# Layer 0 of a four-layer fusion kernel: the spline bases of all batches on ScalarE and VectorE instead of partly on GpSimd

**Profiler page.** The page is one execution under the profiler, slowest core; times in us unless marked ns, Lnnn a source line. Parts: engine busy times, 40 slices in busy tenths (PEclk is TensorE's granted clock), DMA queues, the critical chain, the costliest instruction groups (busy, mean ns, idle before and its releaser), DMA issues. The chain is left out here.

```text
span 2731.3 us, 56742 instructions
## 1 busy us (share of the span) xinstructions
PE 2594.1 (95%) x19818; PEld 1973.6 (72%) x19818; DVE 1547.9 (57%) x4169; ACT 1302.5 (48%) x3618; POOL 643.4 (24%) x626
## 2 busy tenths in 40 slices
PE   5999988999999999989899998999998999989998
PEld 4777765666666666656677766999996777768887
DVE  4787875655555555536788774323325888842222
ACT  4777752343433444331577763333335777732222
POOL 0666661000000000000444431222221111113332
PEclk9999999999999999999999998999999999999999
DMA  4000002000000000010000006999992000069896
GB/s 123 20 18 18 13 1 112 14 13 7 13 7 13 7 13 7 1 35 1 21 19 25 19 7 241 326 326 330 328 326 69 25 19 24 7 221 306 307 311 224
DMA packets 91811, 267.57 MB, mean 98 GB/s; under 512 B 25068, under 2 KB 50804, under 8 KB 77268
## 3 DMA queue, kind: packets, MB, share of 16 engines
q1 hardware_dynamic: 74356, 242.53, 25.6%
q0 software_dynamic: 13632, 18.62, 3.2%
q10 hardware_dynamic: 3616, 3.67, 0.4%
HBM read 248.13 MB, written 16.65 MB: 97 GB/s over the span
## 5 line engine op out<-in xcount | busy, mean ns | idle before, releaser
L1056 PEld LDWEIGHTS a_full_ps<-ident,a_probs 112*125 112x125 f32 x2688 | 367.6, 190 | 141.3 <-issue 71.8
L2130 PEld LDWEIGHTS m_banks<-m_x_inT,m_w 128*128 128x128 f32 x3824 | 435.1, 192 | 15.2 <-issue 13.1
L2130 PE MATMUL m_banks<-m_x_inT,m_w 128*128 128x128 f32 x3824 | 442.2, 276 | 1.4 <-ACT m_x_inT L2201 0.9
L1222 ACT ACTIVATE a_probs<-a_masked,a_negmax 112x375 f32<-112x375 f32 x512 | 305.9, 599 | 272.1 <-DVE a_negmax L1486 272.0
L1056 PE MATMUL a_full_ps<-ident,a_probs 112*125 112x112 f32 x2688 | 412.6, 280 | 18.3 <-DVE a_pT L1512 10.1
L1512 DVE COPY a_pT<-a_full_ps 125x448 f32<-125x448 f32 x448 | 276.4, 621 | 215.4 <-PE a_full_ps L1056 210.4
L956 PE MATMUL a_full_ps<-attention_room 128*125 128x256 f32 (+1 forms) x960 | 333.1, 473 | 8.8 <-ACT a_qT L1212 3.0
L948 PE MATMUL a_full_ps<-attention_room 128*128 128x375 f32 x896 | 321.2, 487 | 11.4 <-PEq L1973 8.6
L1486 DVE CUSTOM_DVE_ANT_0 a_masked<-a_sc_ps,a_mask_add 112x375 f32<-112x375 f32 x512 | 249.6, 544 | 26.2 <-PE a_sc_ps L1043 25.2
L1222 ACT ACTIVATE a_probs<-a_sc_ps,a_negmax 112x375 f32<-112x375 f32 x384 | 216.9, 576 | 85.6 <-DVE a_negmax L1492 85.4
L1043 PE MATMUL a_sc_ps<-a_kT,a_qT 32*112 32x375 f32 (+1 forms) x1792 | 241.9, 514 | 4.9 <-ACT a_probs L1222 3.6
(11 more groups left out here) (252 smaller groups left out, 3456.2 us busy)
## 6 DMA issues: line engine op xcount, KB each, us to landing
m_w<-in_L2f_w SPq DMA_DIRECT2D x105, 1024.0 KB, 7.0
m_w<-in_L3f_w SPq DMA_DIRECT2D x72, 768.0 KB, 4.9
attention_room<-in_ctxT SPq DMA_DIRECT2D x64, 375.0 KB, 3.1
m_w<-in_L3f_w SPq DMA_DIRECT2D x36, 640.0 KB
m_b<-in_L2f_b SPq DMA_DIRECT2D x35, 128.0 KB, 8.2
p_rows<-normed SPq DMA_DIRECT2D x16, 224.0 KB, 6.3
attention_room<-in_L0x_spline_wT SPq DMA_DIRECT2D x1, 2048.0 KB, 10.3
net_room<-in_L1f_w SPq DMA_DIRECT2D x2, 1024.0 KB
```

The source lines that it names most:

```text
L1056: mm = pe.transpose(full_ps[0:KT, bank_at(("turn", i, k), b), (j % 4) * S:(j % 4 + 1) * S], probs[:, i % 2, a, t * KT:(t + 1) * KT], ident ...
L1222: act.activation(probs[:, i % 2, a, 0:SK], src, ACT.Exp, bias=negmax[:, m:m + 1], scale=-1.0 if mask else 1.0, accum_out=rowsum[:, par, n: ...
L2130: mm = pe.matmul(ab_ps[:, (par * FC + f) % RING, i * SLOTS:(i + 1) * SLOTS], w[:, par, c, f * P:(f + 1) * P], x_inT[:, c, :], start=(c == ...
```

**Old kernel.**

| | before |
|---|---|
| time, median of 3 runs | 2735.88 us (2735.77 to 2736.48) |
| the profiled execution: its own time / span of the trace | 2733.11 us / 2731.3 us |
| busy over the span: TensorE / VectorE / ScalarE / GpSimd | 95% / 57% / 48% / 24% |
| 100 to 140 us (layer 0, steady): TensorE / VectorE / ScalarE / GpSimd busy | 39.32 / 31.45 / 31.19 / 26.31 us of 40, clock 1.00 |
| 300 to 340 us (the same) | 38.39 / 31.52 / 31.57 / 26.30 us, clock 1.00 |
| 340 to 380 us (end of the steady part) | 34.99 / 27.09 / 24.76 / 24.76 us, clock 0.95 |
| 380 to 420 us (last batches beside the tree) | 27.72 / 30.77 / 16.52 / 25.08 us, clock 0.84 |
| 420 to 460 us (tree) | 36.86 / 23.04 / 9.15 / 2.44 us, clock 1.00 |
| `update` of x by VectorE (L1528) begins at | 241.92 us, and five batches later at 353.40 us: 22.3 us a batch |
| GpSimd, 128 x 896: square L824 / cube L829 / sum L838 | 1702 / 2136 / 2140 ns each, 32 of each |
| ScalarE, 128 x 896: L1243 / L1253 / L1261 | 943 / 950 / 943 ns each |

**Computes.**

```python
def _L0_xattn_ref(x, ctx, ...):                      # 8 heads of 32
    q = x @ wq.T + bq
    attn = softmax(q_h @ k_h.T * d ** -0.5)
    out = layernorm(q + attn @ v, ln_g, ln_b)
    return kan_linear(out)

def kan_linear(x):
    base = silu(x) @ base_w.T
    splines = b_splines(x, grid)                     # 8 cubic bases for each of 256 elements
    return base + splines @ (spline_w * spline_scaler).T
x = x + tanh(g_xattn[0]) * _L0_xattn_ref(layernorm(x), ctx, ...)
x = x + tanh(g_ffn[0]) * _L0_ffn_ref(layernorm(x), ...)   # a tree of 8 levels of routers
```

**Change tried.** GpSimd no longer takes part in the bases. ScalarE makes both squares as well, one half of a batch after the other (`hats`); VectorE makes both cubes and their sum (`cubes`, `add_bases`). GpSimd keeps the powers for the norms and the bias rows of the tree. The sigmoid in silu is ScalarE's Sigmoid for the last two batches, and Tanh as before for the others. In `kan_last` the products, the hats and the walks of the tree are in another order.

```diff
@@ GpSimd
 def kan_body(t, par):
-    if exists(t - 2):
-        for c in range(DC):
-            square(t - 2, c)
-            cube(t - 2, c)
-    if exists(t - 2):
-        add_bases(t - 2, 0)
     if exists(t - 1):
         kan_early(t - 1)
-    if exists(t - 2):
-        add_bases(t - 2, 1)
...
 def kan_last():
     kan_body(LAST, LAST % 2)
-    square(LAST - 1, 0)
     kan_early(LAST)
-    cube(LAST - 1, 0)
     net_rows(LAST - 2)
-    square(LAST - 1, 1)
-    cube(LAST - 1, 1)
-    add_bases(LAST - 1, 0)
-    add_bases(LAST - 1, 1)
-    square(LAST, 0)
-    cube(LAST, 0)
-    square(LAST, 1)
-    cube(LAST, 1)
+    tree.add_bias(pool, 6)
     net_rows(LAST - 1)
-    add_bases(LAST, 0)
-    add_bases(LAST, 1)
-    tree.add_bias(pool, 6)
     net_rows(LAST)
     tree.add_bias(pool, 7)
@@ TensorE, kan_splines
-    pe.wait_ge(s_kp.sem, s_kp.at(b, KAN_BASES[c]))
+    pe.wait_ge(s_built.sem, s_built.at(b, c * BUILT + BUILT_BASES))
@@ TensorE, kan_last
     tree.multiplied(pe, 1)
+    run_use(("kan",), LAST + 1, 1 - par)
+    kan_splines(LAST - 1, 0)
     tree.route(pe, 1)
     tree.turn_x(pe, 2)
-    run_use(("kan",), LAST + 1, 1 - par)
-    kan_splines(LAST - 1, 0)
+    kan_splines(LAST - 1, 1)
     tree.turn_leaves(pe, 0)
     tree.route(pe, 2)
     tree.turn_x(pe, 3)
-    kan_splines(LAST - 1, 1)
+    run_use(("kan",), LAST + 2, par)
+    kan_splines(LAST, 0)
     tree.output(pe, 0)
     tree.turn_leaves(pe, 1)
     tree.route(pe, 3)
     tree.turn_x(pe, 4)
-    run_use(("kan",), LAST + 2, par)
-    kan_splines(LAST, 0)
+    kan_splines(LAST, 1)
     tree.output(pe, 1)
     tree.turn_leaves(pe, 2)
     tree.route(pe, 4)
     tree.turn_x(pe, 5)
-    kan_splines(LAST, 1)
@@ ScalarE
 def bend_over(b):
     act.wait_ge(s_k1.sem, s_k1.at(b, KAN_LNT))
-    act.activation(bend[:], lnT[:], ACT.Tanh, scale=0.5).then_inc(s_ka1.sem, 1)
+    if b < LAST - 1:
+        act.activation(bend[:], lnT[:], ACT.Tanh, scale=0.5).then_inc(s_ka1.sem, 1)
+    else:
+        act.activation(bend[:], lnT[:], ACT.Sigmoid).then_inc(s_ka1.sem, 1)
+def hats(b, c):
+    hat = lambda k: (s_hats.sem, s_hats.at(b, c * HATS + k))
+    act.wait_ge(s_ka1.sem, s_ka1.at(b, KAN_ABS[c]))
+    if has(b, 1):
+        act.wait_ge(s_built.sem, s_built.at(b - 1, c * BUILT + BUILT_BASES))
+    act.activation(near2[:, c], dist[:, c], ACT.Relu, scale=-1.0, bias=2.0).then_inc(s_hats.sem, 1)
+    act.wait_ge(*hat(0))
+    act.activation(sq2[:, c], near2[:, c], ACT.Square).then_inc(s_hats.sem, 1)
+    act.activation(near1[:, c], dist[:, c], ACT.Relu, scale=-1.0, bias=1.0).then_inc(s_hats.sem, 1)
+    act.wait_ge(*hat(HAT_NEAR1))
+    act.activation(sq1[:, c], near1[:, c], ACT.Square).then_inc(s_hats.sem, 1)
@@ ScalarE, kan_body
     for c in range(DC):
         absolute(t - 1, c)
-        near_two(t - 1, c)
-    for c in range(DC):
-        near_one(t - 1, c)
-        square(t - 1, c)
+        hats(t - 1, c)
@@ VectorE
+def cubes(b, c):
+    dve.wait_ge(s_hats.sem, s_hats.at(b, c * HATS + HAT_SQ2))
+    dve.tensor_tensor(near2[:, c], sq2[:, c], near2[:, c], ALU.mult).then_inc(s_built.sem, 1)
+    dve.wait_ge(s_hats.sem, s_hats.at(b, c * HATS + HAT_SQ1))
+    dve.scalar_tensor_tensor(out=near1[:, c], in0=sq1[:, c], scalar=-4.0,
+                             in1=near1[:, c], op0=ALU.mult, op1=ALU.mult).then_inc(s_built.sem, 1)
+def add_bases(b, c):
+    dve.wait_ge(s_built.sem, s_built.at(b, c * BUILT + BUILT_CUBE1))
+    if has(b, 1):
+        dve.wait_ge(s_out.sem, s_out.at(b - 1))
+    dve.tensor_tensor(bases[:, c], near2[:, c], near1[:, c], ALU.add).then_inc(s_built.sem, 1)
@@ VectorE, kan_body
     for group in ahead(t, par, 0):
         row_max(*group)
     if exists(t - 2):
-        kan_cube(t - 2, 0)
+        cubes(t - 2, 0)
     if exists(t):
         copy_turn(t, 0, 1)
...
     if exists(t - 1):
         kan_variance(t - 1, 1 - par)
     if exists(t - 2):
-        kan_cube(t - 2, 1)
+        add_bases(t - 2, 0)
+        cubes(t - 2, 1)
+        add_bases(t - 2, 1)
         kan_silu(t - 2)
@@ VectorE, kan_last (the same replacement for LAST - 2 at its head)
     kan_variance(LAST, par)
+    cubes(LAST - 1, 0)
     kan_update(LAST - 2)
+    add_bases(LAST - 1, 0)
+    kan_early(LAST, par, 1)
+    kan_silu(LAST - 1)
+    cubes(LAST - 1, 1)
+    add_bases(LAST - 1, 1)
+    kan_early(LAST, par, 2)
     norm_net.apply(dve, LAST - 3, LAST - 3)
     net_settle(LAST - 2)
-    kan_early(LAST, par, 1)
-    kan_cube(LAST - 1, 0)
-    kan_cube(LAST - 1, 1)
-    kan_silu(LAST - 1)
-    kan_early(LAST, par, 2)
+    tree.walk(dve, 0)
     norm_net.apply(dve, LAST - 2, LAST - 2)
-    tree.walk(dve, 0)
-    tree.walk(dve, 1)
-    kan_update(LAST - 1)
-    net_settle(LAST - 1)
-    tree.update(dve, 0)
-    tree.walk(dve, 2)
-    kan_cube(LAST, 0)
-    kan_cube(LAST, 1)
-    kan_silu(LAST)
-    norm_net.apply(dve, LAST - 1, LAST - 1)
-    tree.update(dve, 1)
+    cubes(LAST, 0)
+    kan_update(LAST - 1)
+    add_bases(LAST, 0)
+    net_settle(LAST - 1)
+    tree.walk(dve, 1)
+    kan_silu(LAST)
+    cubes(LAST, 1)
+    add_bases(LAST, 1)
+    norm_net.apply(dve, LAST - 1, LAST - 1)
+    tree.update(dve, 0)
+    tree.walk(dve, 2)
+    tree.update(dve, 1)
```

More of the change, by code:

```diff
@@ L429 @@
 KAN_RES, KAN_VAR, KAN_RESN, KAN_LNT, KAN_DIST, KAN_EARLY = 1, 4, 5, 7, (8, 9), 10
-KAN_CUBE1, KAN_LATE = (0, 1), 2
 KAN_TANH, KAN_ABS, KAN_ACTS_EARLY = 0, (1, 2), 3
-KAN_NEAR2, KAN_NEAR1, KAN_SQ1, KAN_ACTS_LATE = (0, 1), (2, 4), (3, 5), 6
-KAN_SQ2, KAN_CUBE2, KAN_BASES, KAN_POOLS = (0, 2), (1, 3), (4, 5), 6
 LAST = B - 1
+HAT_SQ2, HAT_NEAR1, HAT_SQ1, HATS = 1, 2, 3, 4
+BUILT_CUBE2, BUILT_CUBE1, BUILT_BASES, BUILT = 0, 1, 2, 3
 MOVED = {(("turn", 1, 2), LAST): 2, (("oback",), LAST): 1, (("kan",), LAST - 1): 1}
@@ L641, in attention_stage @@
             s_setup = sig("setup", 1)
-            s_k1, s_k2 = sig("kan_dve_early", KAN_EARLY), sig("kan_dve_late", KAN_LATE)
-            s_ka1, s_ka2 = sig("kan_act_early", KAN_ACTS_EARLY), sig("kan_act_late", KAN_ACTS_LATE)
-            s_kp = sig("kan_pool", KAN_POOLS)
+            s_k1, s_ka1 = sig("kan_dve_early", KAN_EARLY), sig("kan_act_early", KAN_ACTS_EARLY)
             s_pow2 = sig("rstd2_ready", 1)
@@ L648, in attention_stage @@
             s_silu = sig("silu_ready", 1)
+            s_hats, s_built = sig("hats", 2 * HATS), sig("bases_steps", 2 * BUILT)
             tree.enter(sb, sig, sc_ps, norm_net)
@@ L819, in kan_early @@
                     pool.tensor_tensor(rstd2[:], rstd2[:], core.minus_half[:], ALU.pow).then_inc(s_pow2.sem, 1)
[L821 to L838, removed]
-                def kan_body(t, par):
-                    if exists(t - 2):
-                        for c in range(DC):
-                            square(t - 2, c)
-                            cube(t - 2, c)
-                    if exists(t - 2):
-                        add_bases(t - 2, 0)
+                def kan_body(t, par):
                     if exists(t - 1):
                         kan_early(t - 1)
-                    if exists(t - 2):
-                        add_bases(t - 2, 1)
                     if exists(t + 2):
@@ L1261, in absolute @@
                     act.activation(dist[:, c], dist[:, c], ACT.Abs).then_inc(s_ka1.sem, 1)
-                def near_one(b, c):
+                def hats(b, c):
+                    hat = lambda k: (s_hats.sem, s_hats.at(b, c * HATS + k))
+                    act.wait_ge(s_ka1.sem, s_ka1.at(b, KAN_ABS[c]))
                     if has(b, 1):
-                        act.wait_ge(s_kp.sem, s_kp.at(b - 1, KAN_BASES[c]))
-                    near(b, c, near1, 1.0)
+                        act.wait_ge(s_built.sem, s_built.at(b - 1, c * BUILT + BUILT_BASES))
[5 more added lines that the diff above has]
+                    act.activation(sq1[:, c], near1[:, c], ACT.Square).then_inc(s_hats.sem, 1)
                 def copies(t, par, i, pos):
@@ L1312, in kan_last @@
                     tree.copy_xT(act, 0)
-                    b = LAST - 1
-                    bend_over(b)
+                    bend_over(LAST - 1)
                     for c in range(DC):
[L1316 to L1321, removed]
+                        absolute(LAST - 1, c)
+                        hats(LAST - 1, c)
                     tree.both_sides(act, 0)
@@ L1324, in kan_last @@
                     tree.copy_weights(act, 1)
-                    for c in range(DC):
-                        absolute(LAST, c)
+                    bend_over(LAST)
+                    absolute(LAST, 0)
+                    hats(LAST, 0)
                     tree.both_sides(act, 1)
                     tree.copy_xT(act, 2)
-                    for c in range(DC):
-                        near_two(LAST, c)
+                    absolute(LAST, 1)
+                    hats(LAST, 1)
                     tree.copy_leaves(act, 0)
@@ L1333, in kan_last @@
                     tree.copy_xT(act, 3)
-                    for c in range(DC):
-                        near_one(LAST, c)
```

(12 more changed lines are left out.)

**Outcome.** The edit cost 2.2% of the run time.

| | before | after |
|---|---|---|
| time, median (4 runs each, measured together) | 2735.82 us | 2796.27 us (2793.59 to 2797.52) |
| the profiled execution: its own time / span | 2733.11 / 2731.3 us | 2797.52 / 2795.7 us |
| GpSimd busy over the span | 643.4 us | 452.1 us |
| first to thirteenth `update` of x by VectorE | 87.89 to 353.40 us: 22.13 us a batch | 97.17 to 424.50 us: 27.28 us a batch |
| from there to the last update of the tree | 97.3 us | 90.3 us |

The changed kernel is slower by 60.4 us: ratio 1.0222, 95% interval 1.0208 to 1.0237. The spans differ by 64.4 us. Twelve periods at 5.15 us more make 61.8, the first product's cycle 8.3, a later start 1.0, and the end gives 7.0 back: 64.1 in all.

A forecast was written before the change was run, and what follows sets the result against it. Layer 0 was taken as bound by the loop of VectorE's list and TensorE's spline product: 2.3 to 2.9 us a batch, 30 to 38 us in 13 batches, less 10 to 15 in the tail, about 20 lost: 2756 us, range 2731 to 2776.

The forecast's parts named there:

- The cause of the loss: Steady part of layer 0: four added VectorE operations lengthen the loop through the spline product; net 2.3 to 2.9 us a batch.
- the other half of the loop: Steady part: TensorE's spline product, from `resn` to VectorE's update of x, taken at 7.1 us.
- VectorE's own term: Steady batch: four operations of 128x896 add 4.0 us on VectorE, against 2.7 us back, about 1 us of it no gain.
- the relief from GpSimd: VectorE's norm (2.10 us against 0.41) and two other operations run faster without GpSimd beside them: 2.7 us a batch.
- the scores: VectorE's row maxima then wait for the scores, so about 1 us of the 2.7 us won back is no gain.
- ScalarE's part: Two extra squares, 1.9 us, ahead of ScalarE's value copies may hold TensorE by half a microsecond a batch.
- The end: Tail: tree walks without GpSimd beside them and 11 operations taken over by VectorE win 10 to 15 us.
- The rival: Relief covers the four operations, period stays 22.3 us, tail's 10 us remain: about 2726 us; faster by over 0.2%: 0.14.

**Why the prediction was right in direction and wrong in size.**

The prediction said 2756 us, with a range of 2731 to 2776. The kernel came out slower, as foretold, but at 2796.3 us, 40 us beyond the forecast.

- **The cause of the loss, said rightly.** TensorE starts the spline product as soon as VectorE has written the normalised residual `resn`, and VectorE's list can't go on to its update of x before the product is done; the four added operations lie in that loop. The trace after shows them there, 1.0 us apart. The steady period grew from 22.13 to 27.28 us. Over twelve periods that is 62 us, as much as the whole measured loss of 60; the first batch lost 9 us more and the end gave 7 back. With two of the four operations put back on GpSimd the kernel took 2745.9 us.
- **The step that failed: the other half of the loop was taken as fixed.** The sum had "2.3 to 2.9 us a batch", VectorE's side and half a microsecond for ScalarE, with the product at its old 7.1 us; TensorE's clock had no term. But VectorE's delay became a wait of 2.03 us of TensorE for silu, the granted clock read 0.50 for 6.8 us, and the product took 8.99 us. With four extra products, whose result is overwritten, put ahead of that wait, the product was back at 7.10 us, the period fell from 27.3 to 25.4 us and the time from 2796.3 to 2776.3 us. So 20 us, a third of the loss and half of the 40 us that the forecast missed by, was the clock.
- **VectorE's own term was a little small.** At full clock the period was 25.4, 3.3 us above before, where 2.3 to 2.9 were foretold. By the traces four operations add 4.1 us, the relief from GpSimd takes off 1.9, and VectorE waits 1.1 us more for TensorE (0.65 of it for the scores, foretold as about 1 us): 3.3. The relief had been counted as 2.7 us, with 2.10 us for the norm from one batch; but in the steady batches that norm took 1.06 and 2.10 us in turn (0.41 after). Half a microsecond counted for ScalarE hid a part of this miss. With the two sums given back to GpSimd the kernel took 2745.9 us at 23.3 us a batch: two operations of 1.0 us less took 4.0 us from each batch, half of it by way of the clock.
- **ScalarE's part was rightly called small, but for the first batch.** Its two extra squares alone, on the kernel before, gave 2740.3 us, not to be told from before, and 0.25 us a batch. In the first batch, which has no spline product before it, the changed kernel lost 8.3 us where the sum had counted one ordinary batch. TensorE waited there 4.6 us for ScalarE's value copies, then 1.7 us for silu and 0.9 for `resn`, with stretches at half clock. With ScalarE's squares alone the same wait of 4.6 us stood there, but the cycle was only 3.7 us longer; so ScalarE's squares account for less than half of the 8.3. Even this is uncertain, since a kernel whose first batches were unchanged waited 2.6 us at that spot where the one before waited 1.0.
- **The end was rightly seen as a gain, and sized for itself.** 10 to 15 us were foretold. With the new way for the last two batches alone the kernel took 2726.0 us, 10.6 us less than before. A walk of the tree that took 8.80 us beside GpSimd took 2.38; what the new order and the Sigmoid bring beside that was not measured. In the changed kernel the end gave only 7.0: there the sums of one more batch stand in it, and TensorE waits 1.8 us for a copy of VectorE and goes on at a lower clock.
- **The rival,** relief from GpSimd covering the four operations (2726 us), did not come; the relief is real, but with 1.9 of 4.1 us a batch less than half of what was added.

**What to carry to other kernels.**

When a wait of the matrix engine appears that wasn't there, the price is not the wait alone: what it works on next may be in the same loop and run at half clock. Look in the trace before the change for the spot at which TensorE and the moved work are tied together, and ask how long TensorE would stand still there. The same move can lose in one stage and win in the next: here it lost 5 us a batch in a loop that was full, and it won 11 us behind it, together with a new order of the pieces. Before a relief is put into a sum, look at several batches; one row of 2.10 us stood here for a mean of about 1.6.

**What the runs showed of the hardware.**

- A wait of 2.03 us (once 2.38), behind steady work, went with a granted clock of 0.50 for 6.8 us, in each batch from 139 us on; waits of 0.96 and 1.26 us, a few products further on in the batch, left it at 1.00.
- A product of float32 is two records in the trace: nine products of 128x256 showed as 18 and took 4.05 us.
- VectorE beside GpSimd: the norm of 112x256 (a tensor_scalar) took 1.06 or 2.10 us, and 0.41 without it, the cube of 128x896 1.45 and 1.08 us, a walk of the tree (seven tensor_tensor of 112x8) 8.80 and 2.38 us, the row maxima (a tensor_reduce) 1.77 us in both. The Trainium skill, "SBUF — State Buffer", section "Who interferes with whom", states that tensor_scalar in its two-port mode contends with GpSimd, that an operation with two SBUF inputs contends with a GpSimd instruction that reads SBUF, and that tensor_reduce never contends on this chip. The durations agree; the mode does not show in a trace, and the row maxima here read PSUM.
